# Attention block on one core: two tiles turned and two scored in one stretch, with both copies ahead of the exponentials and both subtractions ahead of the maxima

### What is the reference?

```python
xn  = group_norm(x, 32 groups) * norm_g + norm_b
qkv = qkv_w @ xn + qkv_b                       # (1536, 1024)
w   = softmax((q * s)^T (k * s)), s = 64**-0.25  # per head, 1024 x 1024
a   = w @ v                                    # (512, 1024)
out = x + proj_w @ a + proj_b
```

### What does the change do?

The loop goes by periods of two tiles (J, 512 in all) instead of steps. The two tiles' transposes and the next two tiles' scores stand in one stretch of TensorE's list: turn the first tile, score two, turn the second. Then come both attention blocks, then the dense chunk. The PSUM banks of "turned" and "dense" become one ring of three: in a period the first tile takes two of them, the second tile takes the third and the first tile's first bank, and the dense chunk the bank left over. So the second transposition waits for the first tile's first bank to be copied and subtracted, and `pT_lo` counts every bank. On VectorE both subtractions of the first tile stand ahead of the two maxima; on ScalarE the chunk's eviction and all four copies stand ahead of the two exponentials. The reciprocals of the row sums go to DRAM in a turned store instead of through TensorE; the value bias is folded once into the output bias; group-norm products go through a scores bank; q is swapped in halves.

```diff
-STATS_STEPS = [2, 4, 6, 8, 10, 12, 14, 16]
...
+PERIODS = 32
+STATS_AT = [1, 2, 5, 6, 9, 10, 13, 14]
+MEAN_AT, VARIANCE_AT, AFFINE_AT = 15, 16, 17
...
-        turned = psum("turned", [P, 2, HALF])
+        turned = psum("turned", [P, 3, HALF])
...
-        dense = psum("dense", [P, HALF])
...
+        def turned_bank(J, tile, bank):
+            return turned[:, (2 * J + 2 * tile + bank) % 3, :]
+        def dense_bank(J):
+            return turned[:, (2 * J + 1) % 3, :]
...
         @block.tensor
-            def turn_rows():
-                nc.tensor.transpose(dense[0:8, 0:P], recip[:, :], ident[:, :]).then_inc(rows_turned, 1)
...
+            def period(b, j, J, first, final):
+                c = 2 * j + 2
+                scored = not (final and j == PERIODS - 1)
+                pe.wait_ge(probs_ready, 2 * J + 1)
+                if J:
+                    pe.wait_ge(pT_lo, 4 * J)
+                turn_tile(J, 0)
+                if scored:
...
+                    score_tile(c)
+                pe.wait_ge(probs_ready, 2 * J + 2)
+                if scored:
+                    score_tile(c + 1)
+                if J == 0:
+                    pe.wait_ge(*drained(-1, BEFORE[-1]))
+                elif chunk_at(b, j - 1):
+                    pe.wait_ge(*drained(b if j else b - 1, chunk_at(b, j - 1)))
+                pe.wait_ge(pT_lo, 4 * J + 1)
+                turn_tile(J, 1)
+                if J >= 4:
...
+                    for s in (2 * (j % 4), 2 * (j % 4) + 1):
+                        attend(half, s, s == ST - 1)
+                if chunk_at(b, j):
+                    pe.wait_ge(pT_lo, 4 * J + 2)
+                    dense_chunk(b, chunk_at(b, j), dense_bank(J))
+                if (not final and j in (MEAN_AT, VARIANCE_AT)) or (first and j == FOLD_AT):
+                    pe.wait_ge(probs_ready, 2 * J + 3)
...
         @block.scalar
+            def period(b, j, J, first, final):
...
+                    drain_dense(at_batch, dense_count(at_batch, *chunk[1:]), chunk, dense_bank(J - 1))
+                turned_hi(J, 0, 0)
+                turned_hi(J, 0, 1)
...
+                turned_hi(J, 1, 0)
+                turned_hi(J, 1, 1)
+                if scored:
+                    exp_tile(b, 2 * j + 2)
+                    exp_tile(b, 2 * j + 3)
...
         @block.vector
-            def bias_att(b, half):
...
+            def period(b, j, J, first, final):
+                scored = not (final and j == PERIODS - 1)
+                turned_lo(J, 0, 0)
+                turned_lo(J, 0, 1)
+                if scored:
+                    max_tile(b, 2 * j + 2)
+                    max_tile(b, 2 * j + 3)
+                turned_lo(J, 1, 0)
+                turned_lo(J, 1, 1)
...
+                if j % 4 == 3 and J >= 4:
+                    scale_att(J // 4 - 1)
...
         @block.sync
-            def spread_rows(b, half):
...
+            def rows_to_dram(half):
...
+                    sp.dma_start(recip_dram[half % 2].rearrange("t q -> q t"), recip[:, :]).then_inc(rows_out, 16)
```

More of the change, by code:

```diff
@@ L63, in dense_schedule @@
 def dense_schedule():
-    order = [("q", 1, 0), ("k", 1, 0), ("q", 1, 1), ("p", 0, 0), ("k", 1, 1), ("p", 0, 1), ("p", 0, 2), ("p", 0, 3),
[3 rows of a table removed]
[L70 to L76, removed]
+    order = [("q", 1, 0), ("k", 1, 0), ("k", 1, 1), ("p", 0, 0), ("p", 0, 1), ("p", 0, 2), ("p", 0, 3), ("q", 1, 1),
[3 rows of a table added]
+    return [(n, *chunk) for n, chunk in enumerate(order)]
 def attention_block(nc, x, norm_g, norm_b, qkv_wT, qkv_b, proj_wT, proj_b, out):
@@ L97, in attention_block, with signals_of, chunk_at, dense_count @@
     FIRST_DENSE = len(BEFORE)
[L99 to L110, removed]
+    def signals_of(first, last):
+        kept = [d for d in DENSE if not (first and d[1] == "p") and not (last and d[2] == 4)]
+        if not last:
+            kept += [(MEAN_AT + 0.5, "g", 0, 0), (VARIANCE_AT + 0.5, "g", 0, 1)]
+        if first:
+            kept.append((FOLD_AT + 0.5, "f", 0, 0))
+        return sorted(kept)
+    def chunk_at(b, j):
+        if j < 0:
+            return chunk_at(b - 1, j + PERIODS) if b else None
+        chunk = DENSE[j]
+        if (b == 0 and chunk[1] == "p") or (b == B - 1 and chunk[2] == 4):
+            return None
+        return chunk
+    def dense_count(b, kind, pair, part):
+        count = FIRST_DENSE + sum(len(signals_of(n == 0, n == B - 1)) for n in range(b))
+        return count + [d[1:] for d in signals_of(b == 0, b == B - 1)].index((kind, pair, part)) + 1
     with ExitStack() as ctx:
@@ L217, in attention_block @@
         att_scaled = sem("att_scaled")
[L218 removed]
+        v_bias_split = sem("v_bias_split")
+        bias_folded = sem("bias_folded")
         att_hi = sem("att_hi")
@@ L235, in x_of, with drained @@
             return x_in[:, n % X_BUFS, :]
+        def turned_bank(J, tile, bank):
+            return turned[:, (2 * J + 2 * tile + bank) % 3, :]
+        def dense_bank(J):
+            return turned[:, (2 * J + 1) % 3, :]
         def first_bank(i):
-            return scores[:, 1, 0:HALF] if i >= 2 and i % 2 == 0 else dense[:, :]
+            return scores[:, 1, 0:HALF] if i >= 2 and i % 2 == 0 else dense_bank(-1)
         def last_proj_bank(part):
-            return scores[:, 0, 0:HALF] if part % 2 == 0 else dense[:, :]
+            return scores[:, part % 4 // 2, part % 2 * HALF:(part % 2 + 1) * HALF]
+        def drained(b, chunk):
+            _, kind, pair, part = chunk
+            if kind == "p":
+                return proj_biased, N_PROJ * b - N_PROJ + part + 1
+            if kind == "g":
+                return gn_done, 20 * b + (33, 37)[part]
+            return qkv_full, 24 * b + 6 * pair + QKV.index((kind, part)) + 1
         def proj_place(part):
@@ L253, in attention_block, with in_order @@
         block = ctx.enter_context(nc.Block())
-        def in_order(batch):
+        def in_order(period):
             for b in range(B):
-                batch(b, b == 0, b == B - 1)
+                for j in range(PERIODS):
+                    period(b, j, PERIODS * b + j, b == 0, b == B - 1)
         @block.tensor
@@ L287, in dense_chunk @@
                     last = nc.tensor.matmul(bank[:, 0:CT], group_mean[:, :], src, start=True, stop=True)
+                elif kind == "f":
+                    pe.wait_ge(w_ready, len(W_PARTS) + 1)
+                    pe.wait_ge(v_bias_split, 2)
+                    for o in range(CT):
+                        for c in range(CT):
+                            last = split_product(bank[:, o:o + 1], lambda i: w_proj[:, i, c, o * P:(o + 1) * P],
+                                                 lambda i: v_bias[:, i, c:c + 1], c, CT)
                 elif kind == "v":
@@ L308, in dense_chunk @@
                 else:
-                    if kind == "q" and pair == 4:
+                    if pair == 4 and (kind, part) in (("q", 0), ("k", 1)):
                         pe.wait_ge(xn_lo, 8 * b + 8 + 4 * (part + 1))
@@ L313, in dense_chunk @@
                         pe.wait_ge(w_ready, 1 if kind == "q" else 2)
+                    if is_batch(b, 0) and pair == 1 and (kind, part) == ("q", 0):
+                        pe.wait_ge(w_ready, len(W_PARTS))
                     o = (0 if kind == "q" else C) + h * P
@@ L332, in score_tile, with attend @@
                 last.then_inc(scores_ready, 1)
-            def attend(t, s):
-                half = t // 8 - 1
-                buf = half // 2 % 2
+            def attend(half, s, last_block):
+                buf = half % HB // 2 % 2
                 for j, (i, k) in enumerate(((0, 0), (1, 0), (0, 1))):
@@ L351, in turn_tile @@
                         rows = slice(bank * HD, (bank + 1) * HD)
-                        last = nc.tensor.transpose(turned[:, bank, s * HD:(s + 1) * HD],
-                                                   probs[rows, t % 2, s * P:(s + 1) * P], ident[rows, rows])
+                        last = nc.tensor.transpose(turned_bank(J, tile, bank)[:, s * HD:(s + 1) * HD],
+                                                   probs[rows, tile, s * P:(s + 1) * P], ident[rows, rows])
                         if s == ST - 1:
@@ new lines, in period @@
+            def period(b, j, J, first, final):
[6 more added lines that the diff above has]
+                if scored:
+                    pair = c // NT
+                    if c % NT == 0:
+                        pe.wait_ge(q_swapped[0], 32 * (CT * b + pair + 1))
+                        pe.wait_ge(k_swapped, 32 * (CT * b + pair + 1))
+                    if c % NT == 8:
+                        pe.wait_ge(q_swapped[1], 32 * (CT * b + pair + 1))
+                    if not final and j - 1 == MEAN_AT:
+                        pe.wait_ge(gn_done, 20 * b + 33)
+                    if not final and j - 1 == VARIANCE_AT:
+                        pe.wait_ge(gn_done, 20 * b + 37)
+                    if first and j - 1 == FOLD_AT:
```

(250 more changed lines are left out.)

181 lines of the change are left out of this document (50 added, 131 removed), and 6 rows, old and new, of the table order.

### Where does the old version spend its time?

One profiled execution on the slowest core, in us unless ns is written; L12 is line 12 of the kernel. 1 busy time (PEld: TensorE's weight loads), 2 busy tenths in 40 slices (PEclk: granted clock), 3 DMA queues, 4 the chain that ended last, 5 costly groups with the idle time before them and its releaser, 6 DMA issues.

```text
span 3540.5 us, 92870 instructions
## 1 busy us (share of the span) xinstructions
PE 3482.4 (98%) x39616; PEld 1951.2 (55%) x39616; DVE 2976.3 (84%) x4423; ACT 2669.1 (75%) x4873; POOL 929.2 (26%) x794
## 2 busy tenths in 40 slices
PE   6999999999999999999999999999999999999998
PEld 3555555555555555555555555555555555555554
DVE  7888888888888888888888888888888888888885
ACT  5777777777777777777877777777777777777775
POOL 3122322323223232222322223232232322323222
PEclk9999999999999999999999999999999999999999
DMA  3122221222212222122221212222122221222112
GB/s 108 40 58 67 64 88 37 73 76 64 88 32 81 67 61 88 43 80 58 68 84 55 73 51 83 67 61 82 40 80 71 69 85 35 70 79 61 52 35 84
DMA packets 185884, 235.12 MB, mean 66 GB/s; under 512 B 18560, under 2 KB 112768, under 8 KB 185472
## 3 DMA queue, kind: packets, MB, share of 16 engines
q1 hardware_dynamic: 185472, 229.20, 21.9%
HBM read 136.33 MB, written 34.08 MB: 48 GB/s over the span
## 4 chain that ended last, share of the span: by engine, by line
PE 96%; DVE 2%; ACT 0%; issue 0%; POOL 0%; DMA 0%; POOLq 0%; SPq 0%; DVEq 0%
PE dense L266 39%; PE scores L330 21%; PE att_acc L340 20%; PE turned L352 15%; DVE pT L606 1%; PE dense L359 1%; DVE neg_max L599 1%; PE scores L266 0%; PE dense L287 0%; ACT pT L494 0%; POOL xn L776 0%; DVE stats L565 0%; DVE w_qkv L726 0%; DMA pT<-x 0%; DMA k_swap<-k_nat 0%
## 5 line engine op out<-in xcount | busy, mean ns | idle before, releaser
L599 DVE TENSOR_REDUCE neg_max<-scores 128x1 f32<-128x1024 f32 x1024 | 1251.6, 1222 | 505.2 <-PE scores L330 495.1
L494 ACT ACTIVATE pT<-turned 128x512 f16<-128x512 f32 x2048 | 1111.4, 594 | 538.5 <-PE turned L352 532.7
L606 DVE TENSOR_TENSOR pT<-turned,pT 128x512 f16<-128x512 f32 x2048 | 1308.3, 680 | 13.8 <-ACT pT L494 9.3
L483 ACT ACTIVATE probs<-scores,neg_max 128x1024 f32<-128x1024 f32 x1024 | 1145.0, 1118 | 11.1 <-DVE neg_max L599 11.0
L330 PE MATMUL scores<-k_nat,q_nat 64*128 64x512 f16 x3072 | 839.5, 380 | 4.3 <-DMA k_swap<-k_nat 2.8
L330 PE MATMUL scores<-k_swap,q_swap 64*128 64x512 f16 x3072 | 839.5, 380 | 0.0
L352 PEld LDWEIGHTS turned<-ident,probs 64*128 64x128 f32 x16384 | 644.9, 139 | 295.1 <-DVE pT L606 165.0
L340 PE MATMUL att_acc<-pT,v_sb 128*64 128x512 f16 x6144 | 764.6, 384 | 0.0
L352 PE MATMUL turned<-ident,probs 64*128 64x64 f32 x16384 | 695.5, 225 | 26.3 <-DVE pT L606 26.3
L266 PE MATMUL dense<-xn,w_qkv 128*128 128x512 f16 x3048 | 703.7, 381 | 1.4
L266 PEld LDWEIGHTS dense<-xn,w_qkv 128*128 128x128 f16 x3048 | 278.4, 98 | 321.0 <-issue 5.9
(11 more groups left out here) (65 smaller groups left out, 1701.3 us busy)
## 6 DMA issues: line engine op xcount, KB each, us to landing
x_in<-x SPq DMA_DIRECT2D x240, 256.0 KB, 3.4
q_swap<-q_nat SPq DMA_DIRECT2D x128, 256.0 KB, 3.7
recip_rows<-recip_dram SPq DMA_DIRECT2D x256, 128.0 KB, 3.0
resid<-x SPq DMA_DIRECT2D x128, 256.0 KB, 3.3
out<-out_sb SPq DMA_DIRECT2D x128, 256.0 KB, 2.4
k_swap<-k_nat SPq DMA_DIRECT2D x128, 128.0 KB, 2.4
att<-att_spare SPq DMA_DIRECT2D x32, 256.0 KB, 3.1
pT<-qkv_wT SPq DMA_DIRECT2D x3, 768.0 KB, 8.5
```

The source lines that it names most:

```text
L483: nc.scalar.activation(probs[:, t % 2, :], scores[:, t % 2, :], ACT.Exp, bias=neg_max[:, t % 4:t % 4 + 1], accum_out=row_sum[:, t // 8 % 2 ...
L494: nc.scalar.activation(pT[:, t // 8 % 2, 0, :, t % 2, q0:q0 + HD], turned[:, bank, :].rearrange("p (s q) -> p s q", q=HD), ACT.Copy).then_ ...
L599: nc.vector.tensor_reduce(neg_max[:, t % 4:t % 4 + 1], scores[:, t % 2, :], AX.X, ALU.max, negate=True).then_inc(max_ready, 1)
L606: split = nc.vector.tensor_tensor(part[1], turned[:, bank, :].rearrange("p (s q) -> p s q", q=HD), part[0], ALU.subtract)
```

### What were the times without the change?

| | |
|---|---|
| median time | 3544.29 us |
| the profiled execution: time, span | 3542.22 us, 3540.5 us |
| TensorE (PE) matmuls, busy | 3482.4 us (98%) |
| VectorE (DVE) busy | 2976.3 us (84%) |
| ScalarE (ACT) busy | 2669.1 us (75%) |
| GpSimd (POOL) busy | 929.2 us (26%) |
| chain that ended last | PE 96%, DVE 2% |
| granted clock of PE | 0.997 |

### What was expected?

TensorE, 98% busy, was taken to bound the kernel. The second turn's wait (+102 us over 512 periods) and the row sums leaving TensorE (-26 us) gave +76 us: 3620 us, range 3575 to 3660.

### What happened to the run time?

The edit cost 10.5% of the run time.

The changed kernel takes 3914.88 us (median of 4 runs) against 3543.78 us before in the same job: 371 us more, a ratio of 1.1049 (95% interval 1.1029 to 1.1068).

The account below looks back on a forecast made before the run.

Parts of the forecast that it names:

- row sums that leave TensorE: Transposed row sums no longer on TensorE: an estimated 0.2 us saved in each of 128 half-pairs, -26 us.
- The mechanism that was forecast: TensorE's second turn waits for the first tile's first bank, copied and subtracted: 6.88 us a period, 0.20 more, +102 us.
- the step from the subtraction's start to the second turn's start: Last part of the path to TensorE's second turn: one subtraction of about 0.68 us with its signal, 0.74 us.
- The eviction at the head of ScalarE's list: ScalarE's eviction of the chunk ends just as the first bank is ready and should add nothing.
- The strongest way to the other side: First turn needs no drain, copies start sooner, wait is hidden: about 6.55 us a period, some 3450 us; faster had chance 0.11.
- the lost change: On TensorE, two turns and two scores in one stretch lose one change of shape, a drain; without waits roughly 6.55 us.
- The round of 6.68 us that the forecast started from: TensorE's round of two tiles before the change, from score to score (1723.42 to 1730.10).

### Why was the prediction wrong: the turned store was booked as a gain?

The forecast was 3620 us, +76. In each period TensorE's second transposition ("turn") was to wait for the first tile's first bank to be copied and subtracted, some 0.2 us, +102 in all, less 26 us for the row sums that leave TensorE. Measured were 3915 us, +371. Slower was right; the main cause was not in the sum. Of the 295 us that were missed, 251 are the turned store; the other 44 are about what the usual period comes to, which is 0.09 us longer than forecast (46 us over 512 periods).

**Main cause: the turned store, 251 of the 371 us.** The change writes the reciprocals of the row sums to DRAM turned, 1024 pieces of 4 bytes, where the kernel before turned them on TensorE and wrote rows of 512 bytes. The store takes 8 to 12 us, and an output store issued just behind it landed after 11.8 us. With the same bytes written as they lie, in 128 pieces of 32 bytes, it lands in 1.8 us and the kernel takes 3663.69 us instead of 3914.88. With only this store put into the kernel before, that one goes from 3543.78 to 3711.82 us. The profile's count of packets shows the layout: 343583 with the turned store, 228895 with the straight one, a difference of 114688, which is 128 stores of 1024 less 128 pieces. The Trainium skill, "DMA: Bandwidth & Descriptors", section "Rules for kernel authors", says that an access whose last dimension isn't contiguous becomes one descriptor an element; this count of packets agrees.

**The step that failed.** The term for the row sums that leave TensorE, -26 us, looked only at the engine that was relieved, and put the store that took the work over at nothing. The gain itself was about right: the rounds that turn the row sums last 6.87 us in the median before and 6.68 in the run that has only the turned store instead, 0.19 us in each of 128, or 24 us. But the work went to a queue that also carries output stores, and the store's price, 251 us here, was never set against the time that the eviction of a projection chunk can wait. The kernel before had a store of the same 4 KB that took little time (issued at 1713.72 us, the rows read back from 1716.09 on; 1.2 us in the median of 128), but in 8 rows, not in 1024 pieces; the line in the diff that lays down the turned layout of the store was the place to stop.

**How the store reaches TensorE.** ScalarE evicts a projection chunk into one of two buffers, and may only when the output store of two chunks earlier has landed. In the new list that eviction stands ahead of all four copies of its period, so a late store stops copies, subtractions and TensorE's second turn one after another. All 128 turned stores are slow (the rows are read back 8 us or more after each was issued, 2.8 in the median with the straight store), but only two such evictions an image are caught: in periods 6 and 25 the changed kernel loses 181 us against the run with the straight store, and ScalarE waits 167.7 us for output stores, with the straight store not at all. Another 65 us go in periods 8, 9 and 21, which evict no projection chunk; their cause stays open. In the kernel before with only the turned store, the path is yet another: VectorE waits 148 us, with the scaling of the attention rows, for the reciprocals to be read back.

That the queue's list waits for the store is not enough to explain it: with that wait placed one period later, behind the output stores, the time was 3923.12 us, and an output store issued 1.3 us behind the turned one landed after 11.72 us. The same page of the Trainium skill, section "Queues, rings and completion order", has descriptors consumed in ring order on each DMA engine; the 11.72 us behind a turned store, against a median of 2.4 us for the output stores of the run with the straight one, fit that. Whether the order in the ring or the load on the DMA engines holds them up was not separated: no run put the turned store on another queue.

**The mechanism that was forecast was real, and under-sized.** The second turn does wait for the first tile's first bank. With the two attention blocks moved into that gap (on top of the straight store) the usual period falls from 6.97 to 6.69 us and the time from 3663.69 to 3531.28 us: 132 us, where +102 was forecast. The period was forecast as 6.88 us. The copy came 0.75 us after the first turn's start (forecast 0.74) and the subtraction 0.63 us later (0.65); the step from the subtraction's start to the second turn's start took 0.84 us (0.70 and 0.14 in the chain) and not 0.74.

**What held, and what did not.** The eviction at the head of ScalarE's list ends as the first bank is ready, and adds nothing in an ordinary period: 0.69 us of eviction in one chain and 0.69 of the first turn in another lead to the same copy. The strongest way to the other side, that the wait is hidden, did not come about in the changed kernel. Its price, 6.55 us a period and 3450 us, wasn't reached either where the wait was filled: the period is 6.69 us there, although that order too has one change of shape less than a round before. So the 0.13 us that the lost change was to save did not show. (The round of 6.68 us that the forecast started from is also one of the shorter ones: the median of the 511 rounds before is 6.77.) With the wait filled and no turned store the kernel ends 12 us, or 0.35%, below the one before; that this is what is left of the row sums' gain was not tested.

### What carries over to other kernels?

Work that leaves a busy engine for a DMA queue is not gone: look at the number of pieces, not at the bytes, and then at what else goes through that queue and who waits for it. When a new order makes a product wait for a copy and a subtraction, add up that path from the rows and put work of at least that length in between, here the attention blocks and not only two scores. A list that puts an eviction ahead of everything else of its period makes every delay of that eviction the whole period's. And a slow store can do harm by more than one wait: here by an eviction in one order of the lists, and by the reading back of its own bytes in the other.

### What did the runs show of the hardware?

A store of 4 KB took 1.8 us in 128 pieces and 8 to 12 us in 1024, and output stores of 256 KB issued 0.4 and 1.3 us behind such a one landed after 11.8 and 11.7 us. TensorE was also stopped in the middle of a dense chunk by nothing that the profile shows, soon after a turned store (the chain of the changed kernel, in period 8 of image 1; the store was issued at 327.51):

```profile
331.96 2.17 PE turned L290 x37
334.13 1.15 issue
335.28 0.22 PE turned L290
335.50 2.00 issue
337.50 0.77 PE turned L290 x10
```

Among TensorE's waits, such stops sum to 15.4 us in front of dense products and to 38 us in front of all in the changed kernel, and none is listed with the straight store. A late load of instructions would look like this, and the packets that carry instructions were slower: up to 7.8 us, 38 of 313 over 2 us, where none took over 2.0 us with the straight store. But the one of 3.5 us that lies across the stop shown began at 335.10 and ended only after TensorE had gone on, so it isn't what TensorE waited for, and no run varied this: the cause stays open.

A stall costs more than its length. In period 25 of image 1 TensorE was busy for 2.05 of the 6.80 us from 452.2 to 459.0; from 460 to 466 its granted clock was 0.58, so mostly the lower of its levels of 1.2 and 2.4 GHz. The attention blocks took 2.70 us and the dense chunk 3.55, against 1.42 and 2.70. Over the whole execution the granted clock is 0.976 with the turned store and 0.997 with the straight one.
